# A macaron of latent and local attention: the first local normalisation and the sum of M moved ahead of the block change, more banks for the first prototype stage, the last stage unchained, and new order tables

## The chip, the cores and the metric

The kernel runs on all 8 cores of one Trainium2 chip. Each core does the same work on 2 of the 16 sequences of 512 tokens; the cores exchange nothing. The time is the device time of the slowest core, in microseconds (us). The engines are named as in the profile: PE is TensorE, DVE VectorE, ACT ScalarE, POOL GpSimd, SP SyncE.

## The reference

All is float32. x has the shape (16, 512, 128).

```python
x = x + 0.5 * moe(layernorm(x))        # softmax gate over 8 experts, weights under 0.1 dropped, renormalised
x = x + latent_attention(layernorm(x)) # 16 heads of 64, keys and values from a 32-wide latent, causal
x = x + 0.5 * moe(layernorm(x))        # the same experts again
x = x + 0.5 * proto(layernorm(x))      # two nearest of 32 prototypes, a rank-16 map down and up for each
x = x + local_attention(layernorm(x))  # windows of 16 rows, 5 windows of keys, first token seen by all, heads mixed by w_th
x = x + 0.5 * proto(layernorm(x))
```

Since heads are mixed linearly after the local softmax, the kernel folds value, mixing and output weights into one matrix M per head; the sum of M over the heads is what a constant part of the keys is multiplied with.

## The kernel before, in words

A core keeps x in SBUF as 8 tiles of 128 tokens, 4 for each of its two batches (b = 0, 1). Five engines run five instruction queues, each written out in program order; semaphores tie them together. Within a queue nothing overtakes, so the order in which the program issues instructions decides what waits behind what.

Two **main loops** set the pace. `Latent` (32 units of one 128-token query block and 4 heads, in 37 steps of 8 slots) scores, takes the exponential, normalises on POOL, transposes, copies back, multiplies with the latent and, each fourth group, projects out and adds to x. `Local` (16 pairs of windows for 2 batches, in 19 steps of 16 slots) does the same for local attention: first 9 projections, then per step a score (`score`), transposes (`turn`, L1978) of the pair before, two products with the values (`attend`, L1996 and L1998) and, every other step, an output product (`project_out`, L2011 to L2015). In which slot each kind of work is issued stands in tables of numbers (`PE_TURN`, `ACT_Z` and the like).

Beside the main loops run **side stages**, cut into ticks: four uses of `Moe` (65 ticks), four uses of `Proto` (64 ticks), the weight folding (`Weights`, `Fold`). A `Side` object on each engine spreads the ticks of a plan over the slots of the main loop; what a tick issues on which engine is again a table (`LOW_AT`, `DOWN_AT`, ...). Use 0 of `Moe` runs at the very start beside `Prepare`, which transposes weights as they come in; uses 2 (Moe) and 0 (Proto) finish batch 0 beside the second half of latent attention; uses 3 and 1 finish batch 1 at the start of the local loop; uses 2 and 3 of `Proto` follow local attention, the last (`LAST`) alone at the very end.

PSUM has 8 banks: `m.main` (6) and `m.side` (2). The latent loop uses `main[0:3]` for scores and `main[3:6]` for the rest; the local loop uses `main[0:2]` for scores and `main[2:6]` for the rest. Side stages live in the two side banks, so within them matmuls wait until the bank has been read.

A `Proto` use goes: statistics (L119 to L144), reciprocal root on POOL (L157), normalisation (L168), transposes on PE (L177), copy (L182), squares on ACT (L541), distances (L620, L623, ACT L551), a serial search for the two nearest on DVE (L457 to L523, the last gives the weights w), transpose of w (L630), then for each of 4 tiles a product down (`down`, L588), weighting on DVE (`weigh`, L472), 4 transposes (`turn`, L601), a copy on ACT (L563), 4 products up (`up`, L607) onto the bias product (L642), and one addition to x (L531). In the side banks all four downs share one bank, so `down` of tile k waits for the weighting of tile k-1. Before the last use stand 15 dummy matmuls (`keep_warm`, L50), and 15 more ahead of its L630.

**The block change.** The program has two blocks, the first up to the end of latent attention, the second for local attention, with a barrier of all engines between them; the SBUF of the first block's buffers is given to the second. `Local.vector` begins the second block with five clears (L1798 to L1802), waits for M and sums it over the heads (L1804), waits for the first prototype stage of batch 0, and takes the statistics of the first local normalisation; PE turns it (L177), ACT copies it (L182), DVE makes the windows of keys (L1762), and PE starts to project (L1932, L1936).

## Time and profile before

| what | value |
|---|---|
| median of 3 runs | 472.88 us (472.33 to 478.02) |
| the profiled execution | 478.52 us |
| its span on the slowest core | 477.0 us |
| spans of the 8 cores in it | 468.3 to 477.0 us |
| PE, ACT, DVE, POOL busy on the slowest core | 392.0, 245.5, 230.3, 161.7 us |

The times are of whole executions. The profile shows one execution, on its slowest core; its span goes from the first to the last instruction, and 1.5 us of the execution lie around it. In the rows further down a time is the start in us from the beginning of the span, then comes the duration; in brackets is how long the engine stood idle before and what it waited for. One float32 matmul stands in the trace as two records, a transpose as one.

### The profile page before, as it was taken

The numbers are of one execution on the slowest core, as the hardware profiler recorded it, in microseconds if no ns is written. First come the engines' busy times: TensorE is split into PE (matmuls) and PEld (weight loads), VectorE is DVE, ScalarE is ACT, GpSimd is POOL, SyncE is SP. The second block draws the span as 40 slices with busy tenths as digits, with TensorE's granted clock in tenths as the row PEclk, the third lists the DMA queues.
The fourth block names the chain that finished last, engine by engine and source line by source line (L and its number), as shares of the span: only waits on it lengthen the run. The fifth ranks groups of instructions, "written<-read, shape, count | busy, mean of one in ns | idle before, by whom it ended". The sixth has DMA issues, their size and how long they took to land. (4 is left out here: it accounts for less than half of the span.)

```text
span 477.0 us, 11452 instructions; the slowest of 8 cores (468.3 to 477.0 us)
## 1 busy us (share of the span) xinstructions
PE 392.0 (82%) x3719; PEld 293.7 (62%) x3719; DVE 230.3 (48%) x650; ACT 245.5 (51%) x884; POOL 161.7 (34%) x228
## 2 busy tenths in 40 slices
PE   4996568988979997998778078949889999889896
PEld 3883345656847665655556066537667787767765
DVE  2114536573565458765762644445254335443341
ACT  1224426885766786885831045644166547653112
POOL 4204104767544475567640100432031112320010
PEclk9699555998997999998999679967999999889979
DMA  6550002121253353120000000000000000000000
GB/s 160 98 182 3 0 17 72 41 51 38 54 144 123 78 184 95 34 56 3 1 1 0 1 1 2 3 0 2 1 3 1 2 1 4 1 3 1 24 0 23
DMA packets 20521, 18.02 MB, mean 38 GB/s; under 512 B 7536, under 2 KB 15536, under 8 KB 20208
## 3 DMA queue, kind: packets, MB, share of 16 engines
q1 hardware_dynamic: 17584, 13.10, 10.8%
q10 hardware_dynamic: 2880, 4.19, 2.7%
q8 instruction: 32, 0.52, 0.5%
q14 instruction: 25, 0.20, 0.2%
HBM read 7.32 MB, written 2.62 MB: 21 GB/s over the span
## 5 line engine op out<-in xcount | busy, mean ns | idle before, releaser
L1412 POOL TENSOR_TENSOR latent_p<-latent_p,latent_rinv 128x512 f32<-128x512 f32 (+1 forms) x96 | 83.6, 900 | 78.0 <-DVE latent_rinv L1280 77.8
L1355 ACT ACTIVATE latent_p<-bank,latent_nmax 128x128 f32<-128x128 f32 (+3 forms) x128 | 67.2, 537 | 24.9 <-DVE latent_nmax L1275 23.6
L1275 DVE TENSOR_REDUCE latent_nmax<-bank 128x1 f32<-128x384 f32 (+3 forms) x88 | 55.4, 636 | 38.0 <-PE bank L1489 37.7
L1487 PE MATMUL bank<-latent_stack,q_stack 128*128 128x128 f32 (+3 forms) x128 | 52.5, 457 | 8.1 <-DVE lat L1259 5.8
L1499 PE MATMUL bank<-ident,latent_p 128*128 128x128 f32 x320 | 46.3, 285 | 8.9 <-POOL latent_p L1412 3.4
L1867 ACT ACTIVATE local_p<-bank,local_nmax 128x65 f32<-128x65 f32 x128 | 38.8, 325 | 21.7 <-DVE local_nmax L1772 21.7
L1729 POOL TENSOR_TENSOR local_p<-local_p,local_rinv 128x256 f32<-128x256 f32 x32 | 19.7, 617 | 85.6 <-DVE local_rinv L1777 85.6
L1499 PEld LDWEIGHTS bank<-ident,latent_p 128*128 128x128 f32 x320 | 37.0, 148 | 14.6 <-issue 14.4
L1363 ACT COPY latent_pT<-bank 128x512 f32<-128x512 f32 x56 | 32.0, 590 | 17.3 <-PE bank L1499 16.7
L1487 PEld LDWEIGHTS bank<-latent_stack,q_stack 128*128 128x128 f32 x128 | 27.1, 214 | 17.5 <-issue 17.3
L363 PE MATMUL bank<-expert_w,moe_xnT 128*128 128x512 f32 x64 | 34.5, 628 | 1.9 <-DVE x_res L228 1.3
L1512 PE MATMUL bank<-latent_pT,lat 128*32 128x128 f32 x640 | 26.1, 293 | 5.5 <-ACT latent_pT L1363 3.7
L1489 PE MATMUL bank<-causal,identb 128*128 128x128 bf16 x128 | 30.3, 245 | 0.0
L228 DVE SCALAR_TENSOR_TENSOR x_res<-bank,moe_w,x_res 128x128 f32<-128x128 f32 x64 | 22.2, 346 | 16.6 <-PE bank L363 12.1
L2015 PE MATMUL bank<-M,local_zT 128*128 128x128 f32 x256 | 29.9, 275 | 0.0
L50 PE MATMUL bank<-ident 128*128 128x128 f32 x164 | 26.1, 317 | 4.6 <-POOL ident L750 2.8
L2015 PEld LDWEIGHTS bank<-M,local_zT 128*128 128x128 f32 x256 | 29.2, 192 | 0.0
L50 PEld LDWEIGHTS bank<-ident 128*128 128x128 f32 x164 | 24.3, 228 | 6.5 <-issue 6.3
L1867 ACT ACTIVATION_READ_ACCUMULATOR local_p<-bank,local_nmax 128x1 f32 x128 | 27.6, 216 | 0.0
L1355 ACT ACTIVATION_READ_ACCUMULATOR latent_p<-bank,latent_nmax 128x1 f32 x128 | 27.1, 212 | 0.0
L1998 PE MATMUL bank<-local_pT,xwin 64*128 64x512 f32 (+1 forms) x64 | 20.6, 552 | 7.7 <-ACT local_pT L1702 7.7
L305 ACT ACTIVATE moe_part<-bank,moe_w 128x128 f32<-128x128 f32 x64 | 19.0, 372 | 13.6 <-PE bank L363 12.8
(233 smaller groups left out, 756.0 us busy)
## 6 DMA issues: line engine op xcount, KB each, us to landing
q_stack<-q_high SPq DMA_DIRECT2D x56, 64.0 KB, 2.0
q_stack<-q_low SPq DMA_DIRECT2D x56, 64.0 KB, 2.0
Wqk<-in_L_attn_w_qkv SPq DMA_DIRECT2D x2, 512.0 KB
products_per_g<-fold_buf ACTq DMA_DIRECT2D x1, 1024.0 KB, 5.4
rows_per_h<-products_per_g ACTq DMA_DIRECT2D x1, 1024.0 KB, 5.3
products_per_h<-fold_buf ACTq DMA_DIRECT2D x1, 1024.0 KB, 4.2
x_res<-in_L_attn_x_bld SPq DMA_DIRECT2D x2, 256.0 KB, 4.8
expert_w<-in_L_ffn_expert_w SPq DMA_DIRECT2D x1, 512.0 KB, 9.0
```

The costliest lines, as they stand in the source:

```text
L50: nc.tensor.matmul(bank[:, 0:P], m.ident[:, :], m.ident[:, :], start=True, stop=True)
L363: nc.tensor.matmul(m.side[half], self.xnT[:, k * P:(k + 1) * P], m.expert_w[:, half * L:(half + 1) * L], start=True, stop=True).then_inc(s ...
L1275: nc.vector.tensor_reduce(self.nmax[:, u % 2, j0:j1], self.scored(u, beat), AX.X, ALU.max, negate=True).then_inc(self.mx.sem, 1)
L1355: nc.scalar.activation(self.p[:, u % self.PBUFS, j, 0:n], self.scored(u, beat)[:, j - j0, :], ACT.Exp, bias=self.nmax[:, u % 2, j:j + 1], ...
L1363: nc.scalar.copy(self.pT[:, u % 2, k, :], self.bank(job)).then_inc(self.back[False].sem, 1)
L1412: last = nc.gpsimd.tensor_tensor(pu, pu, bc(self.rinv[:, u % 4, j:j + 2], 2, end - start), ALU.mult)
L1487: nc.tensor.matmul(bank[:, j - j0, :], self.qS[:, (b * NG + g) % 2, j, qb * P:(qb + 1) * P], self.latS[:, b, 0:(qb + 1) * P], start=True, ...
L1489: last = nc.tensor.matmul(bank[:, j - j0, qb * P:(qb + 1) * P], m.identb[:, :], m.causal[:, :], start=False, stop=True, skip_group_check=True)
L1499: last = nc.tensor.transpose(bank[:, j * P:(j + 1) * P], self.p[:, u % self.PBUFS, j, k * P:(k + 1) * P], m.ident[:, :])
L1512: last = nc.tensor.matmul(bank[j * LD:(j + 1) * LD, 0:P], self.lat[:, b, k, :], self.pT[:, u % 2, k, j * P:(j + 1) * P], start=(k == 0), s ...
L1867: last = nc.scalar.activation(self.p[:, v % self.PBUFS, g, u % 2 * KW:(u % 2 + 1) * KW], self.scored(u)[:, g, :], ACT.Exp, bias=self.nmax[ ...
L2015: last = nc.tensor.matmul(bank[:, 0:D], self.zT[:, h, k * P:(k + 1) * P], m.M1[:, h, :], start=False, stop=(h == H - 1))
```

## The change

1. **Block change.** The clears of `xnT` and `x_first` go to the beginning of DVE's program, that of `x_const` to ACT's, that of `zT` stays in the second block but on ACT. M is summed in a tick of its own on DVE inside the latent loop, after Moe use 2. The whole first local normalisation with its copies, the bias addition on POOL and the windows of keys become ticks that each engine issues after its latent loop, together with the last 11 ticks of the first `Proto` use, and so ahead of the barrier.
2. **First `Proto` use.** It takes three of the latent score banks once the last exponential is done: four banks for the downs, two for the transposes, one for the ups.
3. **Banks in the local loop.** Scores use the side banks, side stages use `main[0:2]`.
4. **Last `Proto` use.** It no longer waits for the addition of the use before. Its statistics are taken tile by tile behind each addition of local attention; the addition of use 2 is issued after its normalisation. Its downs have `main[2:6]`, its transposes the side banks. Both groups of 15 dummy matmuls are gone.
5. **Tables.** Moe use 0, the first and the last `Proto` use get tables of their own, and all the others are filled anew; the copies of z go all to ACT, those of a pair's probabilities all to DVE.

The core of the diff:

```diff
+class ProtoFirst:
+    WEIGH_AT, DOWN_AT, TURN_AT, BACK_AT, UP_AT = (42, 43, 45, 48), (38, 38, 41, 43), (45, 47, 48, 48), (45, 48, 49, 51), (50, 52, 53, 53)
+    END = 56
...
 class Proto:
-    WARM, WARM_NORM = 15, 15
...
+    def side(self, use):
+
+        return self.m.main[0:2] if use else self.m.side
+
     def down_bank(self, use, k):
-        return self.m.main[k] if use == self.LAST else self.m.side[0]
+        if use == 0:
+            return self.m.main[k] if k < 3 else self.m.side[0]
+        return self.m.main[2 + k] if use == self.LAST else self.side(use)[0]
...
         def tick(use, b, t):
             if t == 0:
-                if use:
+                if use and use != self.LAST:
 
                     dve.wait_ge(self.done.sem, self.done.at(use - 1))
                 dve.wait_ge(*m.x_for_proto[use])
-                norm.vector_partials(use, b, (0, 1))
+                norm.vector_partials(use, b, (NT - 1,) if use == self.LAST else (0, 1))
...
                 norm.vector_apply(dve, use, b, ((0, 1), (2, 3))[t - 9])
+                if t == 10 and use == self.LAST:
+
+                    add(use - 1, b - 1)
...
             if t in (11, 12):
                 act.wait_ge(self.norm.xn_done.sem, self.norm.xn_done.at(use))
+                if use == self.LAST:
+
+                    act.wait_ge(self.o.sem, self.o.at(use - 1))
...
         def down(use, k):
-            if k and use != self.LAST:
+            if use == 0 and k == 0:
+
+                pe.wait_ge(*m.scores_free_for_proto)
+            if k and use not in (0, self.LAST):
...
             if t == 12:
-                if use == self.LAST:
-                    pe.wait_ge(self.done.sem, self.done.at(use - 1))
-                    keep_warm(nc, m, m.side[0], self.WARM_NORM)
-                norm.tensor(pe, use, m.side[0])
+                norm.tensor(pe, use, self.norm_bank(use))
...
             elif t == 43:
-                if use == self.LAST:
-                    keep_warm(nc, m, m.side[0], self.WARM)
                 pe.wait_ge(self.w_done.sem, self.w_done.at(use))
...
 class Fold:
...
+            elif t == self.SUM_AT:
+                dve.wait_ge(self.m1_in.sem, 16)
+                nc.vector.tensor_reduce(m.M_sum[:, :], m.M1[:, :, :].rearrange("p h o -> p o h"), AX.X, ALU.add).then_inc(self.summed.sem, 1)
...
 class Latent:
...
-    WARM = (3, 4)
-    FIRST_STEPS, SWITCH = 8, 21
+    WARM = (7, 6)
+    TAIL_PROTO, TAIL_MOE, TAIL_LATE = 11, 0, 0
+    FIRST_STEPS, SWITCH = 8, 20
...
+        side.start(self.m.latent_tail, 1)
+        side.finish()
...
 class Local:
...
-    BACK_BY_DVE, Z_BY_DVE = (0, False), (0, 1)
+    BACK_BY_DVE, Z_BY_DVE = (1, 1), (0, 0)
...
+    def begin_vector(self, dve):
+        def tick(use, b, t):
+            if t == 0:
+                dve.wait_ge(self.m.proto.done.sem, self.m.proto.done.at(0))
+                self.norm.vector_stats(dve, 0, 0)
+            elif t == 4:
+                self.norm.vector_apply(dve, 0, 0)
+            elif t == 8:
+                self.windows(dve, 0)
+        return tick
...
+                if b == NB - 1 and k:
+
+                    dve.wait_ge(self.added.sem, self.added.at(b, k))
+                    m.proto.norm.vector_partials(m.proto.LAST, b, (k - 1,))
...
-        nc.vector.memset(self.xnT[:, :, :], 0.0).then_inc(self.cleared.sem, 1)
         nc.vector.memset(self.qk[:, :, :, 1, 0:QW], 0.0).then_inc(self.cleared.sem, 1)
-        nc.vector.memset(self.x_first[:, :, :], 0.0).then_inc(self.cleared.sem, 1)
-        nc.vector.memset(self.x_const[:, :, 0:1], 0.0).then_inc(self.cleared.sem, 1)
-        nc.vector.memset(self.zT[:, :, 0:1], 0.0).then_inc(self.cleared.sem, 1)
-        dve.wait_ge(*m.m1_ready)
-        nc.vector.tensor_reduce(self.M_sum[:, :], m.M1[:, :, :].rearrange("p h o -> p o h"), AX.X, ALU.add).then_inc(self.summed.sem, 1)
-        dve.wait_ge(m.proto.done.sem, m.proto.done.at(0))
-        norm.vector_stats(dve, 0, 0)
-        norm.vector_apply(dve, 0, 0)
-        windows(0)
...
+            moe2, moe3 = ticks("moe", moe, 2, 0), ticks("moe", moe, 3, 1)
+            proto0, begin = ticks("proto", proto, 0, 0)[:ProtoFirst.END + 1], [("local", 0, 0, t) for t in range(local.BEGIN_TICKS)]
+            beside_latent1 = moe2 + [("fold", 0, 0, fold.SUM_AT)] + proto0[:len(proto0) - latent.TAIL_PROTO]
```

What the change moves in the queues, at three places. **The block change, DVE.** Before, from the addition of the first `Proto` use (L531) over the two branches that frame the barrier:

```order
L531 TENSOR_TENSOR x_res<-x_res,bank 128x512
L2140 UNCONDITIONAL_BRANCH
L2194 UNCONDITIONAL_BRANCH
L1798 MEMSET local_xnT 128x1088
L1799 MEMSET local_qk 128x16x32
L1800 MEMSET local_x_first 128x256
L1801 MEMSET local_x_const 128x2
L1802 MEMSET local_zT 128x16
L1804 TENSOR_REDUCE local_M_sum<-M 128x128
L119 BN_STATS local_bn<-x_res 128x6 x4
```

Now, from the same addition (L518) to the branches:

```order
L518 TENSOR_TENSOR x_res<-x_res,bank 128x512
L119 BN_STATS local_bn<-x_res 128x6 x4
L127 TENSOR_TENSOR local_sums<-local_bn 128x4
L128 TENSOR_TENSOR local_sums<-local_bn 128x4
L129 SCALAR_TENSOR_TENSOR local_sums<-local_bn 128x4
L136 TENSOR_SCALAR local_mean<-local_sums 128x4
L137 SCALAR_TENSOR_TENSOR local_sums<-local_sums 128x4
L144 SCALAR_TENSOR_TENSOR local_var_eps<-local_sums 128x4
L168 TENSOR_SCALAR local_xn<-x_res,local_mean,local_rstd 128x128 x4
L1863 TENSOR_SCALAR kwin<-local_xnT 128x16x32 x2
L2255 UNCONDITIONAL_BRANCH
L2309 UNCONDITIONAL_BRANCH
```

The statistics, the normalisation (L168) and the windows (L1863) follow the addition directly, and neither clears nor the sum of M (`local_M_sum`, now `M_sum`) stand between them. **On PE, the end of the latent block**, from the third output product of batch 1 (L1522) before:

```order
L1522 MATMUL bank<-Wvo,latent_zT 128x128 x4
L588 MATMUL bank<-BT,proto_xnT 128x512
L601 MATMUL bank<-ident,proto_hw 128x128 x4
L588 MATMUL bank<-BT,proto_xnT 128x512
L601 MATMUL bank<-ident,proto_hw 128x128 x4
L1522 MATMUL bank<-Wvo,latent_zT 128x128 x4
L588 MATMUL bank<-BT,proto_xnT 128x512
L601 MATMUL bank<-ident,proto_hw 128x128 x4
L642 MATMUL bank<-proto_b,proto_wT 128x512
L607 MATMUL bank<-AT,proto_hwT 128x128 x4
L601 MATMUL bank<-ident,proto_hw 128x128 x4
L607 MATMUL bank<-AT,proto_hwT 128x128 x12
```

and now (L1586 is the output product, L641 a down, L654 transposes, L660 ups):

```order
L1586 MATMUL bank<-Wvo,latent_zT 128x128 x4
L641 MATMUL bank<-BT,proto_xnT 128x512 x4
L678 MATMUL bank<-ident,proto_w 128x128
L1586 MATMUL bank<-Wvo,latent_zT 128x128 x4
L654 MATMUL bank<-ident,proto_hw 128x128 x16
L693 MATMUL bank<-proto_b,proto_wT 128x512
L660 MATMUL bank<-AT,proto_hwT 128x128 x16
L177 MATMUL bank<-ident,local_xn 128x128 x4
```

The four downs stand together behind the third output product, the sixteen transposes together behind the fourth, and the transposes of the local normalisation end the block. **A step of the local loop on PE**, one in which batch 1 is projected (L1932 and L1936; now L2037 and L2041). Before:

```order
L1936 MATMUL bank<-kwin,Wqk 128x256
L1932 MATMUL bank<-local_xnT,Wqk 128x256
L1936 MATMUL bank<-kwin,Wqk 128x256
L1978 MATMUL bank<-ident,local_p 128x128 x4
L1998 MATMUL bank<-local_pT,xwin 128x512
L1996 MATMUL bank<-local_pT,xwin 128x8x32
L1998 MATMUL bank<-local_pT,xwin 128x8x32
```

Now:

```order
L2041 MATMUL bank<-kwin,Wqk 128x256
L2085 MATMUL bank<-ident,local_p 128x128 x4
L2037 MATMUL bank<-local_xnT,Wqk 128x256
L2041 MATMUL bank<-kwin,Wqk 128x256
L2105 MATMUL bank<-local_pT,xwin 128x512
L2103 MATMUL bank<-local_pT,xwin 128x8x32
L2105 MATMUL bank<-local_pT,xwin 128x8x32
```

Between the transposes of a pair's probabilities (`local_p`) and the products with the values stand two projections where there was nothing. **The end of PE's queue.** Before, from the bias product of `Proto` use 2 on:

```order
L642 MATMUL bank<-proto_b,proto_wT 128x512
L607 MATMUL bank<-AT,proto_hwT 128x128 x4
L601 MATMUL bank<-ident,proto_hw 128x128 x4
L607 MATMUL bank<-AT,proto_hwT 128x128 x12
L50 MATMUL bank<-ident 128x128 x15
L177 MATMUL bank<-ident,proto_xn 128x128 x4
L620 MATMUL bank<-proto_sq,ident 128x128
L623 MATMUL bank<-protoT,proto_xnT 128x32 x4
L588 MATMUL bank<-BT,proto_xnT 128x512 x4
L50 MATMUL bank<-ident 128x128 x15
L630 MATMUL bank<-ident,proto_w 128x128
L601 MATMUL bank<-ident,proto_hw 128x128 x12
```

Now:

```order
L693 MATMUL bank<-proto_b,proto_wT 128x512
L660 MATMUL bank<-AT,proto_hwT 128x128 x8
L654 MATMUL bank<-ident,proto_hw 128x128 x4
L660 MATMUL bank<-AT,proto_hwT 128x128 x8
L177 MATMUL bank<-ident,proto_xn 128x128 x4
L670 MATMUL bank<-proto_sq,ident 128x128
L673 MATMUL bank<-protoT,proto_xnT 128x32 x4
L641 MATMUL bank<-BT,proto_xnT 128x512 x4
L678 MATMUL bank<-ident,proto_w 128x128
L654 MATMUL bank<-ident,proto_hw 128x128 x16
L693 MATMUL bank<-proto_b,proto_wT 128x512
L660 MATMUL bank<-AT,proto_hwT 128x128 x16
```

The dummy matmuls (L50) are gone, and the last use's sixteen transposes stand together ahead of its bias product and ups.

## Rows read from the trace of the kernel before

**Rows 1.** The page: its head, the engines' busy time, one costly group

```profile
span 477.0 us, 11452 instructions; the slowest of 8 cores (468.3 to 477.0 us)
...
PE 392.0 (82%) x3719; PEld 293.7 (62%) x3719; DVE 230.3 (48%) x650; ACT 245.5 (51%) x884; POOL 161.7 (34%) x228
...
L1355 ACT ACTIVATE latent_p<-bank,latent_nmax 128x128 f32<-128x128 f32 (+3 forms) x128 | 67.2, 537 | 24.9 <-DVE latent_nmax L1275 23.6
```

**Rows 2.** Windows, 60 to 84 us, core 0, then 6: PE, PEld, DVE, ACT, POOL, clock

```profile
60.00:84.00 24.00, 19.19 (x107) 12.86 (x111) 14.06 (x37) 14.06 (x53) 7.33 (x9) 0.73 0.18 45
...
60.00:84.00 24.00, 18.85 (x76) 13.39 (x77) 12.46 (x32) 11.36 (x44) 5.92 (x8) 0.54 0.18 44
```

**Rows 3.** Timeline across the block change: start, duration, instruction, idle before

```profile
261.67 0.69 DVE L531 TENSOR_TENSOR x_res<-x_res,bank 128x512 f32<-128x512 f32 x1 [5.46 <-PE bank L607]
263.52 0.96 DVE L1798 MEMSET local_xnT<- 128x1088 f32 x1 [1.16 <-DVEq L2177]
...
265.25 3.56 DVE L1804 TENSOR_REDUCE local_M_sum<-M 128x128 f32<-128x2048 f32 x1
...
268.72 0.86 DVE L119 BATCH_NORM_STATS2 local_bn<-x_res 128x6 f32<-128x128 f32 x4
...
274.31 1.28 ACT L182 ACT_TABLE_LOAD   x1 [14.75 <-PE bank L177]
275.60 0.58 ACT L182 COPY local_xnT<-bank 128x512 f32<-128x512 f32 x1
...
276.29 0.88 DVE L1762 TENSOR_SCALAR kwin<-local_xnT 128x512 f32<-128x512 f32 x2 [3.30 <-ACT local_xnT L182]
...
276.33 1.19 PE L1932 MATMUL bank<-local_xnT,Wqk 128*128 128x256 f32 x2 [2.11 <-ACT local_xnT L182]
```

**Rows 4.** Timeline of the end of the kernel, TensorE and VectorE

```profile
444.07 2.84 PE L607 MATMUL bank<-AT,proto_hwT 128*128 128x128 f32 x24
...
452.36 0.63 PE L177 MATMUL bank<-ident,proto_xn 128*128 128x128 f32 x4 [0.92 <-DVE proto_xn L168]
...
454.20 0.77 PE L620 MATMUL bank<-proto_sq,ident 128*128 128x128 f32 x2 [1.21 <-ACT proto_xnT L182]
...
456.32 5.96 PE L588 MATMUL bank<-BT,proto_xnT 128*128 128x512 f32 x8
...
462.12 3.51 PE L50 MATMUL bank<-ident 128*128 128x128 f32 x30
...
463.20 0.29 DVE L523 TENSOR_TENSOR proto_w<-proto_first,proto_small 128x128 f32<-128x128 f32 x1
...
465.47 0.27 PE L630 MATMUL bank<-ident,proto_w 128*128 128x128 f32 x1
...
473.62 0.69 DVE L531 TENSOR_TENSOR x_res<-x_res,bank 128x512 f32<-128x512 f32 x1 [5.36 <-PE bank L607]
```

**Rows 5.** Timeline of VectorE: first use of x; prototype statistics in latent attention

```profile
5.11 0.87 DVE L119 BATCH_NORM_STATS2 moe_bn<-x_res 128x6 f32<-128x128 f32 x4 [3.78 <-DMA x_res<-in_L_attn_x_bld]
...
224.16 0.49 DVE L119 BATCH_NORM_STATS2 proto_bn<-x_res 128x6 f32<-128x128 f32 x2 [3.21 <-POOL x_res L347]
```

**Rows 6.** Timeline of TensorE from the third output product to the last ups

```profile
249.12 1.13 PE L1522 MATMUL bank<-Wvo,latent_zT 128*128 128x128 f32 x8
...
256.46 1.10 PE L642 MATMUL bank<-proto_b,proto_wT 128*128 128x512 f32 x2 [0.68 <-DVE proto_hw L472]
...
258.72 2.84 PE L607 MATMUL bank<-AT,proto_hwT 128*128 128x128 f32 x24
```

**Rows 7.** Window of one us in the last stage, columns as in rows 2

```profile
454.00:455.00 1.00, 0.80 (x4) 0.83 (x5) 0.00 (x0) 0.05 (x1) 0.00 (x0) 0.55 0.00 0
```

**Rows 8.** Groups by line of the local loop (280 to 440 us), TensorE and ScalarE

```profile
L1998 PE MATMUL bank<-local_pT,xwin 64*128 64x512 f32 x32 | 19.3, 683 | 7.7 <-ACT local_pT L1702 7.7
...
L1713 ACT COPY local_zT<-bank 128x512 f32<-128x512 f32 x16 | 9.5, 594 | 19.8 <-PE bank L1998 19.4
```

**Rows 9.** The chain of waits, local loop, the copy of a pair's probabilities

```profile
408.23 0.64 ACT local_pT L1702
```

275 lines of the change are left out of this document (170 added, 105 removed).

## The prediction

> **What bounds the kernel now.** I read the page first: it shows the profiled core at a span of 477.0 us, the slowest of eight between 468.3 and 477.0, with TensorE (PE) busy for 82% of it and no other engine above 51% [rows 1]. So PE's queue is the resource, and a change counts where PE stands still or runs slowly. The windows over the eight cores show why this core is the slowest: between 60 and 84 us it ran 18.85 us of PE work at a granted clock of 0.54, where core 0 had 0.73, and put through 76 matmuls against 107 [rows 2]. A share near 0.5 is the 1.2 GHz level, 1.0 is 2.4 GHz. The whole profiled execution took 478.52 us, 1.5 more than its span; the three runs have a median of 472.88. I work in the profiled time and move the result to the median at the end: the 5.6 us between them are of the size by which the cores of this one execution differ.
>
> The timeline shows two places where PE waits long for a serial chain, and the change goes to both.
>
> First, the block change between latent and local attention [rows 3]. The first prototype stage adds to x until 261.67 + 0.69 = 262.36. DVE's first operation of the new block starts 1.16 later. Then DVE clears margins and sums M (3.56), and only at 268.72 begins the local normalisation: statistics, the square root on POOL, the transposes, a table load of ACT at 274.31 (1.28), the copy at 275.60, and the first projection at 276.33. From 262.36 to 276.33 are 13.97 us with four transposes on PE.
>
> Second, the end [rows 4]. The last up-products of batch 0's final prototype stage are over at 444.07 + 2.84 = 446.91. Batch 1's last stage begins its normalisation only after that stage's addition to x, so its transposes start at 452.36, its distances at 454.20, its four down-products at 456.32; DVE has the weights at 463.20 + 0.29 = 463.49, and the last addition ends at 473.62 + 0.69 = 474.31. Two groups of 15 dummy matmuls stand in this stretch; the second, from 462.12, keeps PE until the transpose of the weights at 465.47, 1.98 after the weights were there.
>
> **The change part by part.**
>
> *Term A, the block change: -5.4.* The two large clears go to DVE's start and one clear to ACT's. DVE's first need of x at 5.11 came after 3.78 idle [rows 5], and what is put before it is 268.72 - 263.52 less the sum of 3.56, that is 1.6 at most, so it costs nothing there. The clear on ACT takes the table load with it. The chain from the statistics to the first projection took 276.33 - 268.72 = 7.61; without the table load it is 6.33. It now follows the addition by about 0.2. The window copies (0.88), which lay beside the projections, now stand ahead of the block change, and then come the 1.16 of that change itself: 0.2 + 6.33 + 0.88 + 1.16 = 8.6 instead of 13.97. Behind the block change ACT clears a margin with the first use of its table, another 1.28, while PE makes the first projection; I count nothing for it. Bounds: -6.2 if the window copies overlap, -3.5 if the new block's first matmul and table load come in the way.
> The copy starts within 0.01 of the end of the load [rows 3]. The Trainium skill (ScalarE: Activation LUTs, "What ACT_TABLE_LOAD costs") counts about 1.38 us of drain beside a load of 1.28. By that, term A would be -6.8; the trace shows the load at the page's size and no such drain, and the sum goes by the trace.
>
> *Term B, more banks for the first prototype stage: -0.3.* Its four down-products no longer wait for each other's weighting; they stand in one row. But in PE's order all four now come behind the third output product of the latent attention, where before three were spread in pairs with transposes. From that output's start at 249.12 to the end of the ups (258.72 + 2.84 = 261.56) were 12.44 us [rows 6]. The work now placed there, with 0.117 for a pass of 128 columns (30 in 3.51 [rows 4]; a float32 product takes two passes, a transpose one): two outputs 1.9, four downs 3.5, the weights' transpose 0.3, sixteen transposes 1.9, the bias product 0.9, sixteen ups 3.8, in all 12.3. PE itself is the limit there, so the freed waits buy nothing but what the third output comes earlier; I take 0.3. Bounds: -3.2 if that is much, since DVE's addition for the first output now precedes part of the serial search for the nearest prototypes; +1 if the starts (1.10 for the bias product alone) don't overlap.
>
> *Term C, the sum of M inside the latent loop: +0.3.* It moves, 3.56 long, to DVE's queue just ahead of a pair of row maxima and the first prototype statistics. Those statistics followed an idle 3.21 [rows 5], spent on POOL's additions. So 0.35 sticks out. Bounds: 0, and +3.6 if POOL's additions come earlier and DVE is needed there (their slots are earlier in the new table). Its source came in by DMA a whole stage before; that is no wait.
>
> *Term D, the last stage unchained: -6.5.* Its statistics are taken tile by tile behind each addition; its transposes stand directly behind the ups, since bank and normalisation no longer hang on the other batch. ACT's squares use the buffer of the old stage and wait for the same 446.91. From the transposes to the distances took 454.20 - 452.36 = 1.84 and does so again: distances at 448.75, a gain of 5.45. If the clock is full there, the distance products take half of 456.32 - 454.20 = 2.12, another 1.06 off. Behind the weights the 1.98 of dummy matmuls go. At the full clock that is 8.5. But the dummies were there against a falling clock, and it fell all the same: at 454 us it stood at 0.55 [rows 7], after PE had idled 0.92 and 1.21 [rows 4]. Now PE has the four downs done in about 3.5 after the distances and then stands still for about 3.7 until the weights. I expect the low level then, through the weights' transpose, the sixteen transposes and part of bias and ups. Of that the transposes hide behind DVE's weighting; bias and half the ups at double time cost 0.9 + 1.9, less what was low anyway: +2.0. So -6.5. Bounds: -8.5 with no fall; with everything behind the weights at the low level 1.0 + 3.8 come back, -3.7.
>
> *Term E, the local loop: -3.5.* The banks of scores and side work trade places, which costs nothing. In the order of PE, before, a pair's transposes and its products with the values stood together in steps without an output product, so PE waited for the copy between them: 7.7 in all [rows 8], a typical copy being 0.64 [rows 9]. Now the copy is DVE's (before, ACT held it behind a unit's exponentials), and in the steps of batch 1's projections two of these stand in between, in about half of the places. Half of 7.7 is 3.8. ACT takes all 32 copies of z, 16 more at 0.594; that is 9.5 of the time of an engine that is busy for 51% of the span, and I let 0.3 of it show. Bounds: -7.7, and +4 if the z copies hold up the next bank.
>
> *Term F, the new tables elsewhere: -1.5.* At the start a high-expert product moves forward by several products and one group of transposes moves behind the experts; more dummies (7 and 6 for 3 and 4) precede the latent normalisations. No row shows the effect. The nearest are the stretches of rows 2: if the dummies hold the clock, up to 19.2 x (1 - 0.73) = 5.2 goes; if they only stand in the way, seven of them at 0.22 cost 1.5. In the latent loop the third score now precedes the previous unit's value products. PE idles 18% of the span, and I see no sign either way: 0 with +-4. I take -1.5, near the end where little happens.
>
> Sum: -5.4 - 0.3 + 0.3 - 6.5 - 3.5 - 1.5 = -16.9. In the profiled time 478.52 becomes 461.6; from the median it is 472.88 - 16.9 = 456.0.
>
> **The rivals.**
>
> *The tables give more.* If E and the latent loop each reach most of their good bound (-7 and -4) and the clock holds at the end (-8.5), the sum is -5.4 - 0.3 - 8.5 - 7 - 5.5 = -26.7: 446. For it speaks that PE idles 18%; against it that most pieces of both loops stand in the same order as before.
>
> *Only the two chains move.* M's sum shows fully (+3.6), the end stays at the low clock (-3.7), tables give nothing: -5.4 + 3.6 - 3.7 = -5.5, 467.4. What speaks for it is rows 7, where dummies did not save the clock. The Trainium skill (TensorE: Matmul & The Clock Gate, "What's actually happening") says that the slow clock is the default and activity lifts it; by that rule taking 30 dummies out of a waiting stage argues for this case, and the trace agrees in so far as the fall came after pauses.
>
> *The slow stretch strikes.* All of it works, but more of the slow level falls on the slowest core of a run than in the median of the three, as on core 6 against core 0: 24 x (0.73 - 0.54) = 4.6 of full-clock work, made up at 0.73 in 6.2 [rows 2]: 462.2.
>
> *Slower.* In the latent loop 16 of the 32 units have four score packs. The third now stands ahead of the previous unit's value products and waits for the exponentials of the pack three before it; a head's exponential averages 0.54 on ACT [rows 1], and everything behind on PE waits with it. If each of these units loses 1.5, that is +24 against -16.9: 480.0. It decides from 16.9/16 = 1.1 per unit. Against it: the bank it needs was filled a step earlier, so the exponentials should mostly be done.
>
> **How the numbers follow.** Forecast (450 to 462) 0.56; tables give more 0.18; only the chains 0.14; slow stretch 0.08; slower 0.04. The bound for faster is 2% or 463.4, about what a measurement of this kernel tells from no change. Faster: 0.56 + 0.18 + 0.06 of the slow stretch's 0.08 + 0.02 of the chains' 0.14 = 0.82. Within 2%: 0.15. Slower: 0.03. For 8 in 10 the range takes the forecast, most of the good case and the first two bad ones: 446 to 467.
>
> **What would show it.** Right: M's sum and the local normalisation ahead of the block change, first projection about 8.6 after the first prototype addition; ups of that stage ending 11 to 12.5 after the third output starts; distances of the last stage some 2 after the ups, weights' transpose right behind the weights, clock near 0.5 around it; a shorter wait of value products for their copies. Wrong: a wait of PE for latent exponentials that was not there, DVE's maxima late behind M's sum, or a clock in 60 to 84 us that differs by cores more than now.

## The result, and the profile after

The changed kernel took 473.2 us where the kernel before took 476.0 in alternating runs: ratio 0.9934 with a 95% interval of 0.9914 to 0.9954. Forecast were 456.0 and a gain of 16.9; it gained some 3. In some executions the cores of one die run at a lower granted clock and take some per cent longer; the ratios leave these out (10 of 14 for m2_latent_old, 3 of 6 for n2_start_dummies_old), and of the profiles below only that of m2_latent_old is one, slow on two cores behind its latent loop.

Its profiled execution took 473.43 us. The page, its head and the engines' busy time:

```profile
span 471.9 us, 11350 instructions; the slowest of 8 cores (461.4 to 471.9 us)
...
PE 388.4 (82%) x3671; PEld 292.2 (62%) x3671; DVE 227.8 (48%) x648; ACT 245.1 (52%) x886; POOL 162.0 (34%) x228
...
```

PE's busy share is what it was [rows 1]. To see where the gain went, I cut both executions at the same instructions and took, for each stretch, the median over the eight cores; in brackets the part of it at a granted clock of 0.5 (1.2 GHz; "half clock" below). The last column is the experiment s1 below: the same change with all tables of numbers as before, but for those of the prototype stages.

```text
stretch, us (of it at half clock)       before        changed       s1
start to first latent score         62.25 (19.9)  64.83 (11.5)  61.64 (17.1)
to last output product of batch 0  107.56 (21.3) 109.40 (22.9) 107.66 (21.5)
to last ups of the first prototype  88.76 ( 6.8)  90.29 (17.1)  90.09 (10.2)
to first local projection           15.04 (12.5)   9.50 ( 5.2)   9.50 ( 5.0)
to last local output product       163.49 (18.2) 163.55 (25.5) 162.15 (16.0)
to the end                          32.58 ( 0.4)  29.93 ( 7.6)  29.04 ( 4.6)
median span                            469.6         467.5         459.8
```

("Last output product of batch 0" is where the fourth tile's product starts.) The two chains got shorter by 5.5 and 2.7; the start and both halves of the latent loop got longer by 2.6, 1.8 and 1.5; the local loop is unchanged. The start got longer although less of it lies at half clock, 11.5 against 19.9.

**Block change**, timeline of core 4 (start, duration, instruction, idle before), against [rows 3]:

```profile
269.61 0.69 DVE L518 TENSOR_TENSOR x_res<-x_res,bank 128x512 f32<-128x512 f32 x1 [5.86 <-PE bank L660]
270.40 0.87 DVE L119 BATCH_NORM_STATS2 local_bn<-x_res 128x6 f32<-128x128 f32 x4
...
276.00 0.59 ACT L182 COPY local_xnT<-bank 128x512 f32<-128x512 f32 x1 [10.60 <-PE bank L177]
...
276.69 0.88 DVE L1863 TENSOR_SCALAR kwin<-local_xnT 128x512 f32<-128x512 f32 x2 [2.02 <-ACT local_xnT L182]
...
278.19 1.28 ACT L1987 ACT_TABLE_LOAD   x1 [1.13 <-PEq L2292]
...
278.38 1.19 PE L2037 MATMUL bank<-local_xnT,Wqk 128*128 128x256 f32 x2 [2.48 <-PEq L2292]
...
279.49 0.23 ACT L1987 ACTIVATE local_zT<-ident 128x16 f32<-128x16 f32 x1
```

From the end of the addition, 270.30, to the projection are 8.08, where 8.6 was forecast; the statistics follow after 0.10, no table load stands in the chain, and the one behind the block change lies beside the projection.

**End of the latent loop**, timeline of the same core; three queues stand at one place:

```profile
228.71 3.65 DVE L1085 TENSOR_REDUCE M_sum<-M 128x128 f32<-128x2048 f32 x1
228.93 0.87 POOL L369 TENSOR_TENSOR x_res<-x_res,moe_total 128x128 f32<-128x128 f32 x2
...
229.76 0.73 POOL L357 TENSOR_TENSOR moe_sum<-moe_part 128x256 f32<-128x256 f32 x1
230.63 0.45 POOL L362 TENSOR_TENSOR moe_total<-moe_sum 128x128 f32<-128x128 f32 x1
231.22 0.46 POOL L369 TENSOR_TENSOR x_res<-x_res,moe_total 128x128 f32<-128x128 f32 x1
231.64 1.18 POOL L1474 TENSOR_TENSOR latent_p<-latent_p,latent_rinv 128x256 f32<-128x256 f32 x2
232.28 0.68 DVE L1333 TENSOR_REDUCE latent_nmax<-bank 128x2 f32<-128x512 f32 x1
...
232.97 1.09 PE L1563 MATMUL bank<-ident,latent_p 128*128 128x128 f32 x4 [3.06 <-POOL latent_p L1474]
```

DVE sums M; POOL works off the expert additions, with the normalisation of latent unit 28 behind them; PE stands still for 3.06 for that normalisation. Near the end of this pause, at 232.2, the granted clock falls to half, until 242.5.

**The last stage**, same core, against [rows 4]:

```profile
446.84 1.13 PE L660 MATMUL bank<-AT,proto_hwT 128*128 128x128 f32 x8 [0.21 <-ACT proto_hwT L613]
...
449.96 0.46 PE L670 MATMUL bank<-proto_sq,ident 128*128 128x128 f32 x2 [1.55 <-ACT proto_xnT L182]
...
451.07 3.68 PE L641 MATMUL bank<-BT,proto_xnT 128*128 128x512 f32 x8
...
457.92 0.29 DVE L572 TENSOR_TENSOR proto_w<-proto_first,proto_small 128x128 f32<-128x128 f32 x1
...
458.36 0.45 PE L678 MATMUL bank<-ident,proto_w 128*128 128x128 f32 x1 [3.61 <-DVE proto_w L572]
459.33 1.94 PE L654 MATMUL bank<-ident,proto_hw 128*128 128x128 f32 x8 [0.53 <-ACT proto_wT L609]
...
463.30 1.53 PE L693 MATMUL bank<-proto_b,proto_wT 128*128 128x512 f32 x2
464.67 3.73 PE L660 MATMUL bank<-AT,proto_hwT 128*128 128x128 f32 x32
```

The distances come 1.99 behind the ups, the transpose 0.15 behind the weights; PE stood still for 3.61 before it, and eight transposes then take 1.94, which take 1.12 at full clock (s5 below). The half clock lasts from 457.5 to 464.3. Windows of the same core (PE, PEld, DVE, ACT, POOL busy, granted clock, DMA share, GB/s), the end of the latent loop and the last stage:

```profile
226.00:250.00 24.00, 19.13 (x161) 14.81 (x160) 16.68 (x39) 14.73 (x50) 16.32 (x22) 0.72 0.00 1
457.00:465.00 8.00, 5.82 (x23) 4.42 (x23) 3.71 (x9) 2.61 (x5) 0.00 (x0) 0.57 0.00 0
```

### The profile page after: what moved, and what is told of

The parts are those of the page before. It is cut to its first block and busy times, and to the rows that moved or that the text cites. A ratio compares the mean times of both kernels' runs of the same rounds, so it can differ in the third digit from the quotient of the medians.

```text
span 471.9 us, 11350 instructions; the slowest of 8 cores (461.4 to 471.9 us)
## 1 busy us (share of the span) xinstructions
PE 388.4 (82%) x3671; PEld 292.2 (62%) x3671; DVE 227.8 (48%) x648; ACT 245.1 (52%) x886; POOL 162.0 (34%) x228
## 5 line engine op out<-in xcount | busy, mean ns | idle before, releaser
L1551 PE MATMUL bank<-latent_stack,q_stack 128*128 128x128 f32 (+3 forms) x128 | 55.7, 483 | 14.6 <-DVE lat L1317 7.4
L1563 PE MATMUL bank<-ident,latent_p 128*128 128x128 f32 x320 | 48.4, 293 | 8.2 <-POOL latent_p L1474 4.2
L1563 PEld LDWEIGHTS bank<-ident,latent_p 128*128 128x128 f32 x320 | 38.4, 152 | 16.3 <-issue 16.3
L1972 ACT ACTIVATE local_p<-bank,local_nmax 128x65 f32<-128x65 f32 x128 | 38.7, 327 | 11.5 <-DVE local_nmax L1891 11.5
L1551 PEld LDWEIGHTS bank<-latent_stack,q_stack 128*128 128x128 f32 x128 | 28.7, 226 | 22.9 <-issue 22.3
L1779 ACT COPY local_zT<-bank 128x512 f32<-128x512 f32 x32 | 18.0, 601 | 31.5 <-PE bank L2105 31.5
L1553 PE MATMUL bank<-causal,identb 128*128 128x128 bf16 x128 | 31.5, 251 | 0.0
L50 PE MATMUL bank<-ident 128*128 128x128 f32 x116 | 21.2, 340 | 3.6 <-POOL ident L801 2.8
```

What stands on the lines that cost most here:

```text
L1551: nc.tensor.matmul(bank[:, j - j0, :], self.qS[:, (b * NG + g) % 2, j, qb * P:(qb + 1) * P], self.latS[:, b, 0:(qb + 1) * P], start=True, ...
L1553: last = nc.tensor.matmul(bank[:, j - j0, qb * P:(qb + 1) * P], m.identb[:, :], m.causal[:, :], start=False, stop=True, skip_group_check=True)
L1563: last = nc.tensor.transpose(bank[:, j * P:(j + 1) * P], self.p[:, u % self.PBUFS, j, k * P:(k + 1) * P], m.ident[:, :])
L1972: last = nc.scalar.activation(self.p[:, v % self.PBUFS, g, u % 2 * KW:(u % 2 + 1) * KW], self.scored(u)[:, g, :], ACT.Exp, bias=self.nmax[ ...
```

## The experiments

Fifteen kernels ran, each in five rounds against the kernel before; ratios carry their 95% interval. "Lat2" is the third stretch of the table, the second half of the latent loop. Unless it says otherwise, a kernel is described by its difference from the changed kernel. The batches ran on different chips, on which the kernel before had medians from 475.9 to 479.2; so where the ratios of two batches and the stretches disagree, I go by the stretches. How far these repeat is seen in kernels that share the code of a stretch: the end to 0.1 (29.86 to 29.93), lat2 from 90.2 to 91.0, the start from 63.6 to 64.8, the first latent half from 109.2 to 110.6, the local loop from 162.3 to 163.9. A smaller difference tells nothing. The block change took 9.50 or 9.51 in every changed kernel.

**m1_sum_in_block.** The sum of M in the second block.

```diff
- beside_latent1 = moe2 + [("fold", 0, 0, fold.SUM_AT)] + proto0[...]
+ beside_latent1 = moe2 + proto0[...]
  nc.vector.memset(self.qk[:, :, :, 1, 0:QW], 0.0)
+ nc.vector.tensor_reduce(m.M_sum[:, :], m.M1..., AX.X, ALU.add)
```

> The changed kernel with one edit: the sum of M leaves the latent loop and stands in the second block on DVE, behind the normalisation and the clearing of a margin, where DVE waits about 4.6 us for the second projection. Theory 1 (the sum costs the latent loop): in the changed kernel the 3.65 us sum stands ahead of a pair of row maxima, PE stands still for 3.1 us behind it and the clock falls to 0.5 until about 246 us. Without it the stretch from the last output product of batch 0 to the last score gets 3 to 5 us shorter, its low-clock time falls from 13.7 us to under 6, and the kernel takes about 469.5 (ratio to the kernel before 0.986). Rival (term C as predicted: only 0.3 of the sum shows, and the new latent tables cost the rest): no more than 0.5 us, 473 (ratio 0.993).

Ratio 0.9893 (0.9857 to 0.9929), lat2 91.90, longer. With one tick less the later side work had moved too, so this told nothing yet.

**s6_sum_in_block_tick_kept.** The same with the tick kept, empty.

> The changed kernel with the sum of M in the second block as in the first run, but with its tick in the latent loop kept and empty. In the first run the tick was dropped too, all later side work moved by a place, and the stretch up to the last score became 1.8 us longer instead of shorter. Theory 1 (the sum costs 3 us in the loop, and the moved ticks hid that): stretch from the last output of batch 0 to the last score 61 us instead of 64.3, kernel 470 (ratio 0.987). Rival (the sum costs nothing there because another wait ends at the same time): stretch 64 to 66, kernel 473 (ratio 0.993).

Ratio 0.9945 (0.9908 to 0.9981), lat2 90.19 against 90.29. In the changed kernel the sum costs nothing that can be told (0.1, less than the same code differs by): PE still waited 3.0 for POOL at that place.

**m2_latent_old, m3_local_old, m4_start_old.** One group of tables each as before, all its lines as in the diff ahead of the prediction: the latent slots with SWITCH; the local slots with SIDE and the engines of the copies; the start's slots and dummies. One line of each:

```diff
- PE_SCORE, PE_TURN_A, PE_TURN_B, PE_ATTEND, PE_PROJECT, PE_OUT = (0, 1, 3, 5), 0, 5, 3, 3, 7
+ PE_SCORE, PE_TURN_A, PE_TURN_B, PE_ATTEND, PE_PROJECT, PE_OUT = (0, 1, 4, 5), 0, 4, 3, 3, 7
...
- BACK_BY_DVE, Z_BY_DVE = (1, 1), (0, 0)
+ BACK_BY_DVE, Z_BY_DVE = (0, False), (0, 1)
...
- WARM_FIRST, WARM = 2, (7, 1, 4, 3, 2, 2, 8, 4, 1, 2, 7)
+ WARM_FIRST, WARM = 9, (5, 3, 4, 0, 0, 6, 8, 0, 3, 0, 2)
```

> The changed kernel with the seven lines of slots of the latent loop (and SWITCH 21) as before; the sum of M stays in that loop. Theory 1 (the sum costs, the tables give something back): the loop stays as long or gets up to 3 us longer, 473 to 476 (ratio 0.993 to 1.000). Rival (the new order, a third score pack ahead of the previous value products, is what costs the latent loop its 3.4 us): the loop gets 3 us shorter, 470 (ratio 0.987).

> The changed kernel with the slots of the local loop, the engines of its copies and SIDE as before; banks as in the changed kernel. In the two profiles the stretch from the first projection to the last output takes 163.4 us in both kernels, against the 3.5 us that term E had forecast as gain. Theory 1 (the tables are worth nothing here): within 1 us of the changed kernel, 472 to 474 (ratio 0.992 to 0.996). Rival (term E is right and the low clock, 20.5 us against 6.8 in the first half, eats it whatever the tables are): the old tables lose 3.5 us more, 477 (ratio 1.001).

> The changed kernel with the tables of the start as before: slots of the first expert stage, of the preparation, and the dummies ahead of the first normalisations (9, 5 3 4 0 0 6 8 0 3 0 2 and 3, 4). In the two profiles the first score comes 2.6 us later in the changed kernel. Theory 1 (these tables cost it): first score 2.6 us earlier, 470.6 (ratio 0.988). Rival (the late start is the scatter of one execution, or is given back in the loop because the clock is then full for longer): 473 (ratio 0.993 to 0.995).

m2: ratio 1.0006 (0.9963 to 1.0049), lat2 97.74: the new latent slots are worth 7.4 beside the new expert slots, so the new order as a whole, with the third score pack ahead of the value products, does no harm there. m3: 0.9865 (0.9822 to 0.9908), local loop 164.85 against 163.55, end 28.87 against 29.93: the new local slots gain about 1.3 (the same new code took 162.3 to 163.9) and give 1.1 back behind them. m4: 0.9811 (0.9760 to 0.9863), first score at 61.2 instead of 64.8, and the next stretch 107.9 instead of 109.4: theory 1 on the start holds, and twice its size shows. Both stretches together took 172.9 to 175.1 in the eight kernels with the new tables of the start and the new latent slots, and 167.9 to 170.6 in the eight with the old dummies.

**n2_start_dummies_old.** Of the start's tables only the counts of dummies as before.

> The changed kernel with only the counts of dummy matmuls of the start as before (9 instead of 2 ahead of the first transposes; 5 3 4 0 0 6 8 0 3 0 2 in the preparation; 1 ahead of the first expert product; 3 and 4 ahead of the latent normalisations); the slots of the start stay new. With dummies and slots both old the first score came 3.2 us earlier (61.2 against 64.4). Theory 4 (the dummies do it: at 27 to 38 us the clock is now at half and 18 dummies take 3.3 us instead of 1.8, then more of them stand ahead of the latent stage): first score at 61.5 to 62.5, kernel 471 (ratio 0.989). Rival (the slots do it: the second pair of expert products starts at 36.5 us instead of 30.9 and pushes x): first score at 63.5 to 64.5, kernel 473.

Ratio 0.9785 (0.9739 to 0.9831), first score at 61.70: the dummies alone are 3.1 of the 3.6. Core 4, window from 24 to 36 us, of the changed kernel and of this one:

```profile
24.00:36.00 12.00, 12.00 (x70) 9.94 (x69) 0.10 (x1) 2.96 (x8) 1.19 (x2) 0.64 0.57 183
```

```profile
24.00:36.00 12.00, 12.00 (x97) 9.41 (x97) 1.02 (x2) 4.10 (x12) 1.57 (x3) 1.00 0.35 95
```

Busy all the time in both, and 70 matmuls against 97: in the changed kernel the granted clock falls to half at 26.4 to 29.6 us, among the preparation's work, on all eight cores; with the old counts it stays full from 22 to 40 us on all eight. That this fall is the cause is not shown. Cores 0 and 3 of the changed kernel, with 3.4 us of half clock there and none from then to 57.8, had their first score at 62.2; the other six, with more of it before 57.5, at 64.5 to 66.0. In all, up to the first score, the changed kernel has less half clock than this one (11.5 against 17.3). There are 56 dummies of the start now and were 48. How much of the 3.1 is the clock, how much the dummies in the way, and which count does it was not tried apart.

**s1_structure_only, s2_structure_sum_in_block.** All tables of start, experts, latent and local loop as before (the prototype stages keep their new slots and banks); in s2 the sum also out of the loop, tick kept.

> The changed kernel with every table of numbers of the start, the expert stages, the latent and the local loop as before; what moves the work stays (normalisation and sum ahead of the block change, banks of the first and last prototype stage, last stage unchained, and the prototype stages' own slots). So far the profiles give: block change 5.5 us shorter in every kernel, end 2.7 us shorter, start 3.6 us shorter with the old tables, local loop 1 to 2 us longer with them. Theory 1 (the sum of M stands in the latent loop's way): the latent loop is 3 us or more longer than in the kernel before, 472 (ratio 0.990 to 0.995). Theory 2 (the structure costs nothing in the loop, only the new tables did): loop as before, kernel about 468 (ratio 0.982).

> The same as the structure alone, with the sum of M taken out of the latent loop (its tick there stays and is empty, so that every other tick keeps its place) and put into the second block behind the first normalisation. Theory 1: 3 to 4 us shorter in the latent loop than with the sum in it, 468.5 (ratio 0.983). Theory 2: the same within 0.5 us.

s1: ratio 0.9766 (0.9724 to 0.9807), median 464.1. So the new tables together cost 8 us by the median span (467.5 against 459.8), 4.9 of it up to the last output product of batch 0. s2: 0.9726 (0.9676 to 0.9775), lat2 87.23 against 90.09: here the sum costs 2.9. The same code in n3 and n4 below gave 88.72 and 86.73, so it is 1.4 to 3.4; up to the last score (62.1 with the sum, 59.3, 58.6 and 58.6 without) it is 2.8 to 3.5. Timeline of s1, core 0:

```profile
224.34 3.71 DVE L1085 TENSOR_REDUCE M_sum<-M 128x128 f32<-128x2048 f32 x1
227.98 0.47 DVE L119 BATCH_NORM_STATS2 proto_bn<-x_res 128x6 f32<-128x128 f32 x2
228.37 0.54 DVE L1333 TENSOR_REDUCE latent_nmax<-bank 128x1 f32<-128x384 f32 x1
...
229.82 0.76 PE L1551 MATMUL bank<-latent_stack,q_stack 128*128 128x512 f32 x1 [2.52 <-ACT latent_p L1415]
```

The maxima wait behind the sum, the exponentials behind them, and PE's next score 2.52 for its bank. Without the sum the structure makes lat2 0 to 2.0 shorter than before. That is not the piece that term B had priced: from the start of the third output product to the end of the ups took 12.45 before, 12.94 in the changed kernel and 13.43 with the old latent slots, on nearly every core. What got shorter lies ahead of the third output.

**p1_normalise_early, p2_normalise_early_sum_out, p3_statistics_later.** Three suspects of the pause at 229 to 233 us, taken away one after the other: in p1 the normalisation of unit 28 goes ahead of the expert additions (the diff), in p2 the sum leaves the loop as well, in p3 the prototype statistics of the first stage stand at ticks 4 to 8 for 0 to 4 as well.

```diff
- if slot == self.POOL_NORMALISE:
+ if slot == self.POOL_NORMALISE and s != self.UNITS - 3:
      normalise(s - 1)
+ if (s, slot) == (self.UNITS - 4, 2):
+     normalise(s)
```

> The changed kernel with one operation of POOL moved: the normalisation of unit 28 of the latent loop now stands ahead of the last expert additions to x, where it stood behind five of them. Theory 3 (in the changed kernel two waits lie beside each other: PE waits 3.0 us for this normalisation, which POOL holds behind the expert additions, and DVE sums M in the same 3.65 us; either alone is enough to hold the loop, so taking out one changes nothing, as taking out the sum did: 64.2 us against 64.4 from the last output of batch 0 to the last score): 63.5 to 64.5 us here, kernel within 0.5 us of the changed one, 473 (ratio 0.993). Rival (POOL alone holds it, the sum is hidden): stretch 61 to 62, kernel 470 (ratio 0.987).

> The same, with the sum of M out of the latent loop too (its tick kept and empty; the sum stands in the second block). Theory 3: with both waits gone the stretch takes 60.5 to 61.5 us instead of 64.3, its low-clock time falls from 13.7 us to some 7 or less, kernel 470 (ratio 0.987). Rival (neither holds the loop; it is the low clock that begins before them): stretch stays at 63.5 to 64.5, kernel 473.

> The kernel with the normalisation of unit 28 early and the sum of M out of the loop, and in addition the prototype statistics of DVE four ticks later, so that a copy of transposed probabilities and two row maxima stand ahead of them. In the kernel without this step DVE still stood still for 3.52 us ahead of these statistics, for POOL's last expert addition to x, and PE for 3.63 us behind DVE's copy. Theory 5 (three waits lay beside each other at this place: POOL's normalisation behind expert additions, the sum, and the statistics that wait for x; the loop gets shorter only when all three are gone): no pause of PE over 2 us between 226 and 240 us, stretch from the last output of batch 0 to the last score 60.5 to 62.5 us instead of 64.2 to 64.9, low clock in it under 7 us, kernel 1 to 3 us shorter, ratio 0.981 to 0.985 where its neighbours had 0.986 and 0.987. Rival (the following stretch takes it back, as the prototype stage is then late): stretch up to the end of that stage's ups unchanged, 90.3 us.

Ratios 0.9859 (0.9829 to 0.9888), 0.9869 (0.9832 to 0.9906) and 0.9931 (0.9894 to 0.9968); up to the last score 64.2, 64.9 and 63.3 us, lat2 90.28, 90.81 and 90.41. In p2, with sum and POOL out of the way, PE's longest wait there and what DVE stood still for, core 0:

```profile
PE bank L1575 <- DVE latent_pT L1342: 3.6, 1, 3.6
```

```profile
230.64 0.87 DVE L119 BATCH_NORM_STATS2 proto_bn<-x_res 128x6 f32<-128x128 f32 x4 [3.52 <-POOL x_res L369]
```

The statistics, ahead of a copy that PE needs, wait 3.52 for POOL's last addition to x. In p3 no wait above 1.6 is left there and the last score comes 1.6 sooner than in p2, but the outputs behind it come 1.4 later. So p1 went as theory 3 had it, p2 did not, and p3 removed the pause but gained nothing, as its rival had it. Behind each wait that was taken away stood another, and what holds the stretch when all three are gone stays open.

**t1_only_expert_slots_new.** s1 with one line of new slots.

```diff
- LOW_AT, ... = (27, 41, 52, 56), (34, 40, 47, 54), (29, 46, 53, 57), (34, 40, 47, 56), (41, 43, 56, 57), (57, 57, 62, 62)
+ LOW_AT, ... = (26, 39, 51, 60), (34, 39, 50, 54), (30, 46, 53, 57), (35, 39, 50, 59), (37, 51, 56, 57), (43, 57, 57, 61)
```

> The structure alone (sum of M in the latent loop, ratio 0.9766) with one line more of the change: the new slots of the expert stages 1 to 3. Theory 7 (of all new tables these slots cost the most: beside the old latent slots the stretch from the last output of batch 0 to the last output of batch 1 took 85.0 us with them against 78.1 without, and the local loop 164.9 against 161.9 to 163.1, but those kernels also differed in other tables): 84 to 86 us in the one, 164 to 165.5 in the other, kernel 473 to 475 where the structure alone takes 464 (ratio 0.995 to 1.000). Rival (the loss belongs to the start's tables and to the combination): 78 to 80 and 162 to 163, ratio 0.976 to 0.980.

Ratio 1.0009 (0.9977 to 1.0040), median 476.2 against s1's 464.1: theory 7 holds. Lat2 is 97.35 against 90.09, the local loop 165.41 against 162.15. Core 0, POOL and PE:

```profile
225.01 0.72 POOL L357 TENSOR_TENSOR moe_sum<-moe_part 128x256 f32<-128x256 f32 x1 [6.52 <-ACT moe_part L327]
225.88 0.45 POOL L362 TENSOR_TENSOR moe_total<-moe_sum 128x128 f32<-128x128 f32 x1
226.29 1.18 POOL L1474 TENSOR_TENSOR latent_p<-latent_p,latent_rinv 128x256 f32<-128x256 f32 x2
```

```profile
227.62 1.09 PE L1563 MATMUL bank<-ident,latent_p 128*128 128x128 f32 x4 [6.66 <-POOL latent_p L1474]
```

ACT's expert parts of the last tile stand three ticks later (59 for 56), but POOL's sum of them stands at tick 57 as before, ahead of a normalisation. ACT, same core:

```profile
222.84 0.47 ACT L1415 ACTIVATE latent_p<-bank,latent_nmax 128x256 f32<-128x256 f32 x1 [3.44 <-DVE latent_nmax L1333]
...
224.22 0.64 ACT L327 ACTIVATE moe_part<-bank,moe_w 128x128 f32<-128x128 f32 x2
```

The second half of the parts now comes behind the next unit's exponentials, and these waited for DVE's maxima, as DVE stood still for 2.50 for PE's low expert product (tick 60 for 56). POOL waits 6.52 for the parts, and the normalisation and PE wait with it. The line moved other slots too, and neither of these two was moved alone. In s1 ACT's second parts start at 219.50, and POOL waited 1.96 there:

```profile
220.28 0.73 POOL L357 TENSOR_TENSOR moe_sum<-moe_part 128x256 f32<-128x256 f32 x1 [1.96 <-ACT moe_part L327]
```

**s5_dummies_at_end.** The 15 dummies back ahead of the last transpose of weights.

```diff
+ if use == self.LAST: keep_warm(nc, m, m.side[0], 15)
  pe.wait_ge(self.w_done.sem, self.w_done.at(use))
```

> The changed kernel with the 15 dummy matmuls put back ahead of the transpose of the last stage's weights. In the changed kernel PE stands still for 3.6 us there and the stretch from that transpose to the bias product takes 4.9 us at half clock, against 3.1 at full clock on seven of the eight cores of the kernel before. Theory 1 (without the dummies the clock falls, and that is 1.8 us of term D): transpose at the same time, bias product 1.8 us earlier, 471.4 (ratio 0.9895). Rival (dummies keep PE busy past the weights, as they did on the profiled core of the kernel before, 1.98 us): transpose up to 2 us later and nothing gained, 473.3 (ratio 0.9934).

Ratio 0.9911 (0.9879 to 0.9943), end 28.24 against 29.93. On six cores there is no half clock from the downs to the last ups, and the transpose came no later. On cores 1 and 2 a half-clock stretch lay on the downs; there the dummies ended 1.05 behind the weights, which is the rival's cost, and the end took 29.26. Core 0:

```profile
453.67 3.51 PE L50 MATMUL bank<-ident 128*128 128x128 f32 x30
457.45 0.30 PE L680 MATMUL bank<-ident,proto_w 128*128 128x128 f32 x1 [0.27 <-DVE proto_w L572]
458.43 1.12 PE L654 MATMUL bank<-ident,proto_hw 128*128 128x128 f32 x8 [0.67 <-DVE proto_hw L512]
...
461.17 1.02 PE L695 MATMUL bank<-proto_b,proto_wT 128*128 128x512 f32 x2
```

The kernel before had looked the same on core 0 and five others, where I had read core 6:

```profile
450.39 3.68 PE L588 MATMUL bank<-BT,proto_xnT 128*128 128x512 f32 x8
...
453.90 3.51 PE L50 MATMUL bank<-ident 128*128 128x128 f32 x30
...
457.68 0.30 PE L630 MATMUL bank<-ident,proto_w 128*128 128x128 f32 x1 [0.27 <-DVE proto_w L523]
```

**n3_best_dummies, n4_best_new_local.** s2 with these dummies; and that with the new local slots.

> The version that the runs so far point to: the structure alone, all tables as before, the sum of M in the second block, and the 15 dummies back ahead of the last stage's weights. Without the dummies it had a ratio of 0.9726. Theory 1: the end gets another 1.1 us shorter (bias product 3.7 us after the transpose instead of 4.4, last stretch 8.1 instead of 8.5), 460.5 where the kernel before takes 476 (ratio 0.967 to 0.971). Rival (the clock falls elsewhere instead): ratio 0.9726 or more.

> The best version so far (structure alone, old tables, sum in the second block, 15 dummies at the end; ratio 0.9631), with the new slots and engines of the local loop, the expert slots old. Term E had forecast 3.5 us for them; beside the new expert slots they gave 1.0. Theory 6 (the new local tables are worth about 1 us, and the new expert slots had taken it): loop from first projection to last output 160.5 to 161.5 us instead of 161.9, ratio 0.960 to 0.963. Rival (they were chosen for the new expert slots and lose beside the old ones): 163 or more, ratio 0.966 or more. Term E right after all: 158.4, ratio 0.956.

n3: ratio 0.9631 (0.9596 to 0.9666), median 462.5 against 479.2 on that chip, end 27.93: the lowest ratio, better than both kernels. n4: 0.9695 (0.9640 to 0.9749); local loop 161.54 against 162.00, and the end 28.76 against 27.93. That says nothing of the new local slots: s2 and n3, with the same local code, differ by 1.1, and at the end four cores of n4 have a half-clock stretch on the downs, as in s5 (29.3 against 28.2). Only the 0.28 by which the ups of batch 0's last stage come later goes with the new local slots in every changed kernel.

## Why the prediction was wrong

Two steps failed. The first is the price of the order tables, terms E and F: forecast at -3.5 and -1.5, the new tables together cost some 8 (changed kernel against s1). The second is in term D, which took its prices from a disturbed core: 3.8 too much. All that is not tables was forecast at -11.9 and gave -9.9 (s1 against the kernel before).

*Term A, right.* Forecast -5.4; 5.5 shorter, in all kernels. From the statistics to the window copies took 7.57 before and 6.29 now: the load of 1.28 left the chain and nothing more went. The 1.38 of drain that the Trainium skill (ScalarE: Activation LUTs, "What ACT_TABLE_LOAD costs") counts did not show in either kernel, the use of the new table at 279.49 following the load's end by 0.02.

*Term B, forecast -0.3.* From the third output's start to the end of the ups the changed kernel took 13.0 (256.13 to 269.15) where the kernel before took 12.45, not the 11 to 12.5 named: 0.5 longer, and 1.0 longer with the old latent slots. The sum of 12.3 left no room for the transposes' wait for DVE's weighting (0.61 on core 4) and had the four downs at 3.5, which took 3.60. The third output did come earlier once the sum was out too (s2, n3, n4), by 1.0 to 3.0, so the net is 0 to -2.0 there; the changed kernel had no gain.

*Term C, forecast +0.3.* Nothing that can be told in the changed kernel, as the sum lay beside waits of POOL and DVE. But the cover was the slots', not the structure's: in s1, without that cover, it cost 1.4 to 3.4, at most near the bound of 3.6.

*Term D, forecast -6.5, measured -2.7: the step that failed is the stretch from the distances to the weights' transpose.* The distances came 5.3 sooner (forecast 5.45) and the fall of the clock cost 1.8 (forecast 2.0). The 1.06 for distances at full clock and the 1.98 of dummies behind the weights were there on two cores of eight only: both were read on core 6 [rows 4], the slowest, where a half-clock stretch fell on just this place. On the median core distances to transpose took 8.4 before and 8.4 after. The other 0.9 went to the ups of batch 0's stage, which I had not priced; 0.6 of it is there with the old local slots too (m3). The Trainium skill (TensorE: Matmul & The Clock Gate, "What's actually happening") has the slow clock as default, lifted by activity; s5 agrees, as 15 dummies in the pause there kept the clock full and were worth 1.7.

*Term E, forecast -3.5, measured 0.* "Half of 7.7": waits of PE in the local loop (in total, times, longest), the changed kernel on core 4 and then the one before on core 0:

```profile
PE bank L2105 <- DVE local_pT L1768: 5.9, 4, 2.8
...
PE bank L2085 <- POOL local_p L1795: 3.2, 2, 2.8
```

```profile
PE bank L1998 <- ACT local_pT L1702: 7.7, 6, 1.9
...
PE bank L1978 <- POOL local_p L1729: 1.8, 1, 1.8
```

The wait of the value products fell by 1.8 and not by 3.8 (with the old slots, in s1, it is 6.9); the transposes, which stand at slot 4 of a step instead of 7, now wait 1.4 more for POOL's normalisation, a wait that the prediction did not look at. All local slots together are worth about 1.3 (m3). The new expert slots cost the same loop 2.3 to 3.4 (t1 against s1, s2 and n3). No step had looked at expert slots in the local loop.

*Term F, forecast -1.5, measured +4.4 up to the last output of batch 0: wrong in sign.* I had the clock at 60 to 84 us in view and priced the added dummies of the latent normalisations; what cost 3.1 was the counts of dummies over the whole start (n2), whether by the clock or by standing in the way. In the latent loop "no sign either way" hid two large effects of opposite sign: the expert slots' 7.3 beside the old latent slots, the new latent slots' 7.4 back beside the new expert slots. What the new latent slots do beside the old expert slots was not tried, so how the two share out where both are new stays open.

The rival nearest to the result was "only the two chains move" (467.4), which still had the tables at nothing. The mechanism of "slower" did not come: PE's wait for latent exponentials was 4.1 in all on core 4 and 5.7 on core 0, far from 1.1 in each of 16 units. No rival had the tables cost by expert slots or by the dummies of the start.

By size, in the median spans (2.1 shorter where 16.9 was forecast): D 3.8, E 3.6, start and first latent half 5.9, second half 1.5, together the missing 14.8.

## What to carry to other kernels

Price a change that moves both structure and order tables as two changes, and read the order of every in-order queue around each moved tick: an operation that waits for a neighbour's late product holds all behind it, here 6.7 us of TensorE with a producer moved behind its consumer by a few slots. Read a stage's rows on several cores before pricing it; the slowest core is the one with a disturbance in it. And before calling a wait the cause, ask what else waits at the same place: here three were taken away one after the other without a gain at the end of the stretch, and the sum cost nothing or 1.4 to 3.4 by what stood beside it.

## What the runs showed of the hardware

- Stretches at half clock fall on different work on different cores of one execution: on core 6 of the kernel before from 454 to 461, on core 0 none between 421 and 469. The same stage then takes 11.3 or 8.4 us.
- The pause of TensorE in the last stage cost more than itself: it lasted 3.6 us, the clock was at half from 457.5, near its end, to 464.3, and the work behind it took 1.7 longer than with 15 dummies in the pause (s5, six of eight cores).
- The same dummies cost time where half clock lay on the work ahead of them: on two cores of s5 and two of the kernel before they ended 1.05 and 2.0 behind the weights.
- The counts of dummies of the start alone moved the first latent score by 3.1 us; with 56 of them it came later than with 48, and with less half clock before it.
- Identical code in the local loop (s2, n3) took 163.1 and 162.0, with 20.6 and 17.5 us at half clock: single microseconds there can't be told from one profile.
